# A selective-scan kernel: bf16 remainders on TensorE, and some input products on GpSimd

### What is the reference?

```python
def step(h, inp):
    dt_t, B_t, C_t, x_t = inp
    dA = jnp.exp(dt_t[:, :, None] * A)
    h = dA * h + (dt_t * x_t)[:, :, None] * B_t[:, None, :]
    y = jnp.einsum('bds,bs->bd', h, C_t)
    return (h, y)
```

### Which lines change?

In all three scan stages the remainders are made in `psR`: TensorE multiplies the fp32 value by an identity and adds the high part times minus the identity; ScalarE reads the middle part out of `psR`; TensorE adds minus the middle part; ScalarE reads the low part. `psR`, until now for the output projection (and the centering in `chunked`), has its users in a fixed turn. `parts` has a buffer for each half. In the units of `shared` (six a chunk, four in `chunked`) the two replicas change places: dt*x goes to `psD`, ScalarE copies it to `xs` in SBUF and GpSimd multiplies it by B there; dt goes to `psX`, where ScalarE takes the exponential in place; the scan reads both. `twice` is empty. Some slots move. The diff, cut to its core:

```diff
     "forward": dict(
         held=(0,), conv0=0, conv1=1, step0=3, step1=16, gate0=20, gate1=20, bsel0=24, csel0=28,
-        lost0=3, addlog0=4, addrelu0=5, scale0=7, takehi0=9, takehi1=11, takemid0=13, takemid1=15,
-        lost1=17, addlog1=18, addrelu1=20, scale1=22, takehi2=24, takehi3=26, takemid2=28, takemid3=30,
-        hi0=11, hi1=13, mid0=15, mid1=17, hi2=26, hi3=28, mid2=30, mid3=32,
-        ygate0=22, ygate1=6, out=13, result=14, twice=(4, 5, 7, 8, 9, 11, 12, 15, 17, 19, 21, 23, 25, 27, 29, 31)),
+        lost0=3, addlog0=4, addrelu0=5, scale0=7, lost1=17, addlog1=18, addrelu1=20, scale1=22,
+        hi0=10, resa0=13, mid0=14, resb0=15, lo0=16, hi1=13, resa1=17, mid1=18, resb1=19, lo1=20,
+        hi2=25, resa2=27, mid2=28, resb2=29, lo2=30, hi3=28, resa3=31, mid3=32, resb3=33, lo3=34,
+        stack0=20, stack1=34, ygate0=22, ygate1=6, out=11, result=12, shared=(3, 9, 12, 16, 27, 31), twice=()),
...
     "chunked": dict(
-        center=0, square=1, var0=2, normalize=2, affine=5, keep=18,
-        held=(7, 8), conv0=7, conv1=9, step0=12, gate0=16, gate1=16, step1=20, bsel0=24, csel0=28,
-        lost0=11, addlog0=12, addrelu0=13, scale0=14, takehi0=16, takehi1=17, takemid0=19, takemid1=21,
-        lost1=23, addlog1=24, addrelu1=25, scale1=27, takehi2=30, takehi3=32, takemid2=34, takemid3=36,
-        hi0=18, hi1=19, mid0=21, mid1=22, hi2=32, hi3=34, mid2=36, mid3=38,
-        ygate0=22, ygate1=6, out=13, result=15, twice=(1, 3, 4, 5, 17, 19, 21, 23, 25, 27, 29, 31)),
+        center=0, square=1, var0=2, normalize=2, affine=5, keep=26,
+        held=(7, 8), conv0=7, conv1=9, step0=12, gate0=16, gate1=16, step1=18, bsel0=24, csel0=28,
+        lost0=11, addlog0=12, addrelu0=13, scale0=14, lost1=16, addlog1=17, addrelu1=18, scale1=20,
+        hi0=18, resa0=19, mid0=20, resb0=20, lo0=21, hi1=19, resa1=21, mid1=22, resb1=22, lo1=23,
+        hi2=23, resa2=24, mid2=25, resb2=25, lo2=26, hi3=25, resa3=27, mid3=28, resb3=28, lo3=29,
+        stack0=23, stack1=33, ygate0=22, ygate1=6, out=10, result=12, shared=(6, 12, 25, 29), twice=()),
...
+    users = {"out": 2 * UNITS + plan["out"], **{f"rest{i}": plan[f"resa{i}"] for i in range(4)}}
+    if layer3:
+        users["center"] = plan["center"]
+    starts = sorted((UNITS * (m - 1) + at_slot, name, m) for name, at_slot in users.items() for m in range(CHUNKS))
+    turns = {(name, m): k for k, (_, name, m) in enumerate(starts)}
+
+    def turn(name, m):
+
+        if isinstance(m, int):
+            return turns[name, m]
+        return len(users) * m + turns[name, 10] - 10 * len(users)
...
-        rest = sb("rest", [C, 2, T])
-        parts = sb("parts", [C, 3, 2, T], BF16)
+        parts = sb("parts", [C, 2, 3, 2, T], BF16)
+        negb = sb("negb", [C, 128], BF16)
         stack = sb("stack", [96, 2, 4, 2, T], BF16)
         da = sb("da", [C, DECAYS, T])
+        xs = sb("xs", [C, 2, T])
...
             def stack_up(m, p, b):
 
-                need(eng, lo_ready, 4 * m + 2 * b + 2)
+
+
+                at_slot, chunk = plan[f"stack{b}"] % UNITS, m - 1 + plan[f"stack{b}"] // UNITS
+                if isinstance(chunk, int) and chunk < 0:
+                    need(eng, r_drained, turn(f"rest{2 * b + 1}", m) + 1)
+                else:
+                    wait_drained(eng, f"rep{at_slot + LEAD}", chunk)
                 for part in range(3):
                     for r in range(4):
                         eng.dma_start(stack[32 * part:32 * part + 32, b, r, :, :],
-                                      parts[32 * r:32 * r + 32, part, :, :]).then_inc(stacked[b], 16)
+                                      parts[32 * r:32 * r + 32, b, part, :, :]).then_inc(stacked[b], 16)
...
-                need(eng, rest_ready, 4 * (m - 1) + 2 * b + 2)
+                if not isinstance(m, int) or m >= 1:
+                    need(eng, r_filled, turn(f"rest{2 * b + 1}", m - 1) + 1)
                 eng.tensor_tensor(steps_x[:, b, 1, :], steps_x[:, b, 0, :], xc[p][:, b, :],
                                   ALU.mult).then_inc(dtx_ready, 1)
 
-            def take_hi(m, p, i):
-                b, q = i // 2, i % 2
-                need(eng, hi_ready, 4 * m + i + 1)
-                need(eng, mid_ready, 4 * m + i - 1)
-                eng.tensor_tensor(rest[:, q, :], steps_x[:, b, q, :], parts[:, 0, q, :],
-                                  ALU.subtract).then_inc(rest_ready, 1)
-
-            def take_mid(m, p, i):
-                need(eng, mid_ready, 4 * m + i + 1)
-                if i % 2 and (not isinstance(m, int) or m >= 1):
-
-                    wait_filled(eng, f"rep{8 * i + 7}", m - 1)
-                    need(eng, x_filled, UNITS * (m - 1) + 8 * i + 8)
-                eng.tensor_tensor(parts[:, 2, i % 2, :], rest[:, i % 2, :], parts[:, 1, i % 2, :],
-                                  ALU.subtract).then_inc(lo_ready, 1)
-
             steps = at_plan("lost", lost_part) + at_plan("addlog", add_log)
             steps += at_plan("addrelu", add_relu) + at_plan("scale", scale_x)
-            steps += at_plan("takehi", take_hi) + at_plan("takemid", take_mid)
 
             def chunk(c, p, last):
                 for u in range(UNITS):
+                    if u + 3 in shared:
+                        v = u + 3
+                        wait_drained(eng, f"rep{v}", c)
+                        k = shared.index(v)
+                        eng.tensor_tensor(xs[:, k % 2, :], xs[:, k % 2, :], bb[p][:, :],
+                                          ALU.mult).then_inc(shared_done, 1)
...
-                need(eng, stacked[1 - b], 192 * (m + b))
-                eng.activation(parts[:, 0, q, :], steps_x[:, b, q, :], ACT.Copy).then_inc(hi_ready, 1)
+                need(eng, stacked[b], 192 * m)
+                eng.activation(parts[:, b, 0, q, :], steps_x[:, b, q, :], ACT.Copy).then_inc(hi_ready, 1)
 
             def part_mid(m, p, i):
-                need(eng, rest_ready, 4 * m + i + 1)
-                eng.activation(parts[:, 1, i % 2, :], rest[:, i % 2, :], ACT.Copy).then_inc(mid_ready, 1)
+                need(eng, r_filled, turn(f"rest{i}", m) + 1)
+                eng.activation(parts[:, i // 2, 1, i % 2, :], psR[:, :], ACT.Copy).then_inc(mid_ready, 1)
+
+            def part_lo(m, p, i):
+                need(eng, rest_filled, 4 * m + i + 1)
+                eng.activation(parts[:, i // 2, 2, i % 2, :], psR[:, :], ACT.Copy).then_inc(r_drained, 1)
...
             def exponential(m, p, v):
                 wait_filled(eng, f"rep{v}", m)
-                need(eng, scan_done, m * UNITS + v - DECAYS + 1)
-                eng.activation(da[:, v % DECAYS, :], psD[bank(f"rep{v}", m, p)][:, :], ACT.Exp,
-                               scale=decay[:, v:v + 1]).then_inc(drained, 1)
+                source = psD[bank(f"rep{v}", m, p)]
+                if v in shared:
+                    k = shared.index(v)
+
+                    need(eng, scan_done, (m if k > 1 else m - 1) * UNITS + shared[k - 2] + 1)
+                    eng.activation(xs[:, k % 2, :], source[:, :], ACT.Copy).then_inc(drained, 1)
+                else:
+                    need(eng, scan_done, m * UNITS + v - DECAYS + 1)
+                    eng.activation(da[:, v % DECAYS, :], source[:, :], ACT.Exp,
+                                   scale=decay[:, v:v + 1]).then_inc(drained, 1)
+
+            def exponential_x(c, u):
+                need(eng, x_filled, c * UNITS + u + 1)
+                eng.activation(psX[u % XREPS][:, :], psX[u % XREPS][:, :], ACT.Exp,
+                               scale=decay[:, u:u + 1]).then_inc(xexp_done, 1)
...
+                    if u in shared:
+                        exponential_x(c, u)
...
-                wait_drained(eng, f"rep{u}", c)
-                need(eng, product_done, g + 1)
+                if u in shared:
+                    need(eng, xexp_done, shared_to(c, u))
+                    need(eng, shared_done, shared_to(c, u))
+                    decays, source = psX[u % XREPS][:, :], xs[:, shared.index(u) % 2, :]
+                    decays_back, source_back = psX[u % XREPS][:, ::-1], xs[:, shared.index(u) % 2, ::-1]
+                else:
+                    wait_drained(eng, f"rep{u}", c)
+                    need(eng, product_done, products_to(c, u))
+                    decays, source = da[:, u % DECAYS, :], psX[u % XREPS][:, :]
+                    decays_back, source_back = da[:, u % DECAYS, ::-1], psX[u % XREPS][:, ::-1]
 
                 need(eng, c_done, g - UNITS + 1)
                 need(eng, scan_done, g - UNITS + 1)
-                source = psX[u % XREPS]
                 if rev:
-                    eng.tensor_tensor_scan(hs[:, u, ::-1], da[:, u % DECAYS, ::-1], source[:, ::-1],
+                    eng.tensor_tensor_scan(hs[:, u, ::-1], decays_back, source_back,
                                            hs[:, u, 0:1], ALU.mult, ALU.add).then_inc(scan_done, 1)
                 else:
```

(97 more changed lines are left out.)

1 line of the change is left out of this document (removed).

### Where does the old version spend its time?

One profiled execution on the slowest core, in us unless ns is written; L12 is line 12 of the kernel. 1 busy time (PEld: TensorE's weight loads), 2 busy tenths in 40 slices (PEclk: granted clock), 3 DMA queues, 4 the chain that ended last, 5 costly groups with the idle time before them and its releaser, 6 DMA issues. The chain is left out here.

```text
span 25357.1 us, 442842 instructions
## 1 busy us (share of the span) xinstructions
PE 20833.7 (82%) x104302; PEld 7898.7 (31%) x104302; DVE 22546.6 (89%) x27363; ACT 15649.8 (62%) x24791; POOL 18242.7 (72%) x15394
## 2 busy tenths in 40 slices
PE   7888788888888888887888888888778888888887
PEld 4444444443222222222222222222432222222222
DVE  7777777788999999998999999999868888888988
ACT  4555455514666666666666666666766666666666
POOL 0000111115999999998999999999758888888888
PEclk9999999999999999998888888888889999999999
DMA  5555788742111111111111111111341111111111
GB/s 84 85 85 78 84 84 84 78 101 68 35 36 36 36 36 36 35 37 35 39 39 39 39 39 39 39 39 38 99 132 32 32 31 32 32 31 31 32 32 30
DMA packets 1444871, 1299.49 MB, mean 51 GB/s; under 512 B 638384, under 2 KB 1060528, under 8 KB 1443312
## 3 DMA queue, kind: packets, MB, share of 16 engines
q1 hardware_dynamic: 1436384, 1259.61, 25.5%
q0 software_dynamic: 7056, 25.69, 0.2%
HBM read 303.02 MB, written 206.05 MB: 20 GB/s over the span
## 5 line engine op out<-in xcount | busy, mean ns | idle before, releaser
L442 POOL TENSOR_TENSOR chunked_hc<-chunked_hs,chunked_cc 128x512 f32<-128x512 f32 x3136 | 3945.2, 1279 | 721.5 <-PE chunked_psY L812 368.4
L442 POOL TENSOR_TENSOR backward_hc<-backward_hs,backward_cc 128x512 f32<-128x512 f32 x3136 | 3939.7, 1273 | 279.7 <-DVE backward_hs L661 251.2
L442 POOL TENSOR_TENSOR forward_hc<-forward_hs,forward_cc 128x512 f32<-128x512 f32 x3136 | 3923.0, 1270 | 174.1 <-DVE forward_hs L664 148.3
L664 DVE TENSOR_TENSOR_SCAN chunked_hs<-chunked_da,chunked_hs,chunked_psX 128x512 f32<-128x512 f32 x3136 | 3974.4, 1270 | 0.0
L661 DVE TENSOR_TENSOR_SCAN backward_hs<-backward_da,backward_hs,backward_psX 128x512 f32<-128x512 f32 x3136 | 3971.7, 1269 | 0.0
L664 DVE TENSOR_TENSOR_SCAN forward_hs<-forward_da,forward_hs,forward_psX 128x512 f32<-128x512 f32 x3136 | 3968.9, 1268 | 0.0
L561 ACT ACTIVATE backward_da<-backward_psD,backward_decay 128x512 f32<-128x512 f32 x3136 | 2078.0, 684 | 1143.1 <-PE backward_psD L791 1064.9
L649 DVE TENSOR_TENSOR chunked_psX<-chunked_bb,chunked_psX 128x512 f32<-128x512 f32 x3136 | 2119.0, 678 | 735.5 <-PE chunked_psX L799 694.1
L561 ACT ACTIVATE forward_da<-forward_psD,forward_decay 128x512 f32<-128x512 f32 x3136 | 2071.3, 684 | 1012.2 <-PE forward_psD L791 966.5
L561 ACT ACTIVATE chunked_da<-chunked_psD,chunked_decay 128x512 f32<-128x512 f32 x3136 | 2066.2, 683 | 943.1 <-PE chunked_psD L791 914.1
L649 DVE TENSOR_TENSOR backward_psX<-backward_bb,backward_psX 128x512 f32<-128x512 f32 x3136 | 2109.0, 675 | 187.4 <-PE backward_psX L799 173.5
(11 more groups left out here) (342 smaller groups left out, 44672.7 us busy)
## 6 DMA issues: line engine op xcount, KB each, us to landing
ah_st<-ah_parts SPq DMA_DIRECT2D x1344, 112.0 KB, 4.4
av_st<-av_parts SPq DMA_DIRECT2D x1344, 112.0 KB, 4.7
forward_stack<-forward_parts SPq DMA_DIRECT2D x2352, 64.0 KB, 2.0
backward_stack<-backward_parts SPq DMA_DIRECT2D x2352, 64.0 KB, 2.0
chunked_stack<-chunked_parts SPq DMA_DIRECT2D x2352, 64.0 KB, 2.0
le_hin<-h_att SPq DMA_DIRECT2D x28, 1120.0 KB, 5.8
le_vin<-v_att SPq DMA_DIRECT2D x28, 1120.0 KB, 5.8
forward_xin<-x SPq DMA_DIRECT2D x98, 257.0 KB, 2.8
```

The source lines that it names most:

```text
L442: eng.tensor_tensor(hc[:, u % SUMS, :], hs[:, u, :], cc[p][:, :], ALU.mult).then_inc(c_done, 1)
L664: eng.tensor_tensor_scan(hs[:, u, :], da[:, u % DECAYS, :], source[:, :], hs[:, u, T - 1:T], ALU.mult, ALU.add).then_inc(scan_done, 1)
```

### How fast was the old version?

| | before |
|---|---|
| median of 3 runs | 25358.17 us (25355.9 to 25366.09) |
| profiled execution, its own time | 25358.77 us |
| its span | 25357.1 us |
| VectorE busy, whole span | 22546.6 us (89%) |
| TensorE matmul busy | 20833.7 us (82%) |
| GpSimd busy | 18242.7 us (72%) |
| ScalarE busy | 15649.8 us (62%) |
| mean granted TensorE clock | 0.919 of full speed |
| scans (VectorE), each stage | 3136 = 98 chunks x 32 units |

### Faster or slower?

Slower: a run takes 11.0% more time than it did.

The changed kernel takes 28151.9 us, median of 4 runs (28145.83 to 28173.38), against 25360.98 us before (4 runs): a ratio of 1.1101, 95% interval 1.1087 to 1.1116. It is 2,791 us slower, where 590 us less was forecast.

The account below looks back on a forecast made before the run. VectorE and GpSimd were taken to bound forward and backward together, TensorE's order of work to hold VectorE back in chunked. Ninety-eight chunks of each save 2 x 235 + 118, about 590 us: 24,770 us, 8 times in 10 between 24,300 and 25,400.

Parts of the forecast that it names:

- VectorE and GpSimd would get less to do: Per chunk, GpSimd falls by 1.7 us (chunked 4.2) and VectorE loses some 3.5 us net (chunked 2.3).
- the present 2 to 3 us: Waits per chunk, added unchanged to VectorE and GpSimd busy times both near 56 us.
- has room at 41: ScalarE gains some 6 us a chunk from the change and has room for it at 41.
- TensorE gains about 3 us a chunk: Second matmuls go, identity products come: about 3 us more TensorE work a chunk, to 53 and 57.
- The strongest case for a slower kernel: TensorE and its bank exchange with ScalarE bind: 1.5 us more a chunk, about 25,800 us; slower by over 0.2%: 0.19.
- an exponential with no lead over its scan: Part of the slower case: the scan's exponential is made with no lead; no size of its own given.
- the clock sink for want of doubled matmuls: Part of the slower case: TensorE's granted clock, already at 0.89 to 0.93, sinks without the doubled matmuls.
- the relieved engines would give 2.4 us a chunk of forward and backward: With less VectorE and GpSimd work, forward and backward chunks get shorter by 2.4 us, chunked ones by 1.2.

### Why was the prediction wrong?

The prediction was 24,770 us, from 24,300 to 25,400; the time was 28,152 us. The main cause: the change put steps that VectorE's work depends on behind other work in the fixed order of ScalarE and TensorE, so that VectorE waited. An exponential that the next scan needs stood behind a softplus chain of ScalarE, and TensorE stood until ScalarE had read the one bank (`psR`) in which the remainders are made. Two reorderings of the same work, the exponential moved to the head of its slot and the remainder steps of chunked set a slot further apart, brought the changed kernel from 28,152 to 25,820 us.

- **That VectorE and GpSimd would get less to do: right, and in forward by the size forecast.** A chunk of forward, one of 98, takes 59.7 us before and 65.4 after. In a stretch that lies wholly in forward VectorE is busy 58.1 us a chunk before and 54.8 after: 3.4 less, 3.5 forecast. GpSimd goes from 58.1 to 56.4, 1.7 less, as forecast. In chunked the two fell by 1.7 and 3.7 us, 2.3 and 4.2 forecast. The stretch from which forward's chunk was read as 60.3 us, with 2 to 3 us of waits, ran past the end of that stage; within it VectorE stood about 1.5 us a chunk.
- **That the waits would stay at "the present 2 to 3 us" a chunk: this step failed.** The sum took the busy times down and carried the waits over, though the change puts new links between engines. After it VectorE stood 10.6 us a chunk in forward and 27 in chunked, where it was 7 before. In forward it waited 751 us for the exponential and 225 us for TensorE; in chunked 2,042 us for TensorE (694 before) and 437 for that exponential.
- **That ScalarE "has room at 41" us: right as a share, and beside the point.** ScalarE was busy 69% of forward after the change. But its work runs in the program's order, and the exponential that the next scan needs stood behind six softplus steps and another exponential, about 4 us, in two of six shared units (those whose dt and dt*x copies change places). With it moved to the head of its slot the kernel took 26,607 us, and the scans of forward waited for it no more; by the stages' spans 566 us came back in forward, 439 in backward and 493 in chunked.
- **That TensorE gains about 3 us a chunk: right as work in chunked, wrong as a price there.** With both reorderings made and the clock at 0.93, TensorE is busy 56.8 us a chunk of chunked, 53.6 before the change; 57 was forecast. But as the change ordered it, TensorE stood 8.4 us a chunk until ScalarE had read `psR`, its mean clock was 0.82 and its busy time 64.5 us a chunk. The remainders on TensorE with no shared unit, and with the slots that moved with them, cost chunked 1,431 us; with the steps that need a read set a slot later, 885 of them came back. How much of this the waits cost by themselves, and how much by way of the clock, was not separated. The Trainium skill, Perfetto Trace Analysis, section "Matmuls" (under "Optimizing Tensor Performance"), says that independent matmul groups should rotate through different PSUM banks, so that the evacuation of one overlaps the matmuls of the next. The trace agrees in that four groups a chunk here take turns on one bank, and the next one waits for the read of the last, 97.3 us in 4800 us; the larger wait, 376.5 us, lies within a group, and no run here tried a second bank.
- **The strongest case for a slower kernel was named, with the wrong size and in part the wrong reason.** The prediction put it at 1.5 us more a chunk in all stages; the measured losses are 5.7, 4.2 and 18.4 us a chunk. It had an exponential with no lead over its scan, which is the loss of forward and backward; what cost the time was the work ahead of that exponential in its slot. It had the clock sink for want of doubled matmuls (second issues with the same result). Taking them out of the kernel before left the mean clock at 0.92 and the time at 0.998 of what it was (0.997 to 0.999); putting them back into the changed kernel raised the clock in chunked from 0.82 to 0.88 and gave 341 of the 2,791 us. With both reorderings the clock was 0.93 without any doubles. The Trainium skill, TensorE: Matmul & The Clock Gate, section "What's actually happening", has the throttled clock as the default, which activity releases. The trace agrees: after 4 us in which TensorE was busy 1.22 us, the granted clock went from 1.00 to 0.50.
- **That the relieved engines would give 2.4 us a chunk of forward and backward: not even with the order mended.** With both reorderings forward spans 5,845 us (5,848 before) and backward 5,974 (6,017). In forward GpSimd is then busy 3784 of 4000 us and VectorE 3685, and VectorE's products and scans wait 482 us in the stage, mostly for TensorE (291) and for GpSimd's new product (138); in backward it still waits 142 us for the output projection in `psR`, 5 before the change. So what VectorE lost in work in forward came back as waits. Which of these links holds the chunk of forward at 59.7 us was not isolated, nor what keeps chunked 480 us above its span before.

### What carries over to other kernels?

Where work is moved between engines that each keep a fixed order, price every new handshake before any busy time: ask in which slot the producer issues, what stands ahead of it there, and how many units of lead the consumer had and now has. An instruction that the next step of the bound engine needs goes to the head of its slot; between a read of an accumulator and the matmul that needs the read, leave a slot of other work. If a stage gets slower while all its engines get less busy, look for the handshake first and for the clock second.

### What did the runs show of the hardware?

- Doubled matmuls (second issues with the same result) did next to nothing for the granted clock of the kernel before (mean 0.919 with them, 0.920 without). In the changed kernel, where TensorE stood in gaps, they raised it in chunked from 0.82 to 0.88. Moving the exponential to the head of its slot did as much without them (0.88), and that move together with remainder steps set further apart did more (0.93).
- At a granted clock of one half an fp32 identity product (128x512) took 2.08 us, at the full clock 1.02 us.
- A matmul that had to wait for ScalarE's read of its PSUM bank, issued in the same slot, waited 1.67 us on average (376.5 us, 226 times); set in the next slot, and with no shared units, 0.89 us (146.2 us, 165 times).
- A scan that reads its decay from PSUM and its input from SBUF takes as long, within 1%, as one that reads them the other way round: 1.274 against 1.267 us, means in backward of the changed kernel.
- An exponential in place in PSUM (L596) took 0.65 us, the one from PSUM to SBUF (L591) 0.69 us.
